# A mixture that ends with one half of its tokens: last experts reordered, queries by halves, four places for the down weights

**Profiler page.** How to read it: one execution, slowest core, us unless ns; L and a number is a source line. 1 busy time by engine, 2 the same in 40 slices (tenths; PEclk the granted TensorE clock), 3 DMA queues, 4 the chain that set the end, 5 groups by cost and what they waited for, 6 DMA issues and landing times.

```text
span 481.1 us, 14427 instructions
## 1 busy us (share of the span) xinstructions
PE 447.8 (93%) x5923; PEld 338.0 (70%) x5938; DVE 323.5 (67%) x754; ACT 229.5 (48%) x531; POOL 165.4 (34%) x263
## 2 busy tenths in 40 slices
PE   7899899989998899999878999999999888999996
PEld 3567666884676456777746787877777656899886
DVE  6887457654675799888736955545543568688785
ACT  1435663303356341667776424444443447556651
POOL 4446522343374211888550212112210320121191
PEclk9999989999999999999999999999999999999999
DMA  8990006430000000000010211122212202124221
GB/s 276 343 193 7 25 1 211 144 117 25 3 5 3 1 1 1 4 5 3 3 46 0 78 35 56 57 67 59 56 46 68 68 2 84 31 82 145 102 59 52
DMA packets 29473, 30.81 MB, mean 64 GB/s; under 512 B 2256, under 2 KB 25312, under 8 KB 29408
## 3 DMA queue, kind: packets, MB, share of 16 engines
q1 hardware_dynamic: 28240, 28.22, 20.4%
q10 hardware_dynamic: 1168, 1.66, 1.2%
HBM read 29.29 MB, written 0.59 MB: 62 GB/s over the span
## 4 chain that ended last, share of the span: by engine, by line
PE 71%; issue 9%; POOL 8%; DVE 5%; ACT 4%; DMA 2%; SPq 0%; ACTq 0%; POOLq 0%; DVEq 0%
PE psum L624 68%; POOL k_blk L1695 2%; POOL rstd_slot L1753 2%; DMA wT<-in_projections 1%; POOL q_blk L1723 1%; DVE stats L1899 1%; POOL shift_slot L1755 1%; POOL x_tok L1738 1%; POOL w_up_lo L1765 1%; PE psum L1107 1%; DVE x_tok L2115 1%; PE psum L768 1%; POOL rstd L1686 1%; POOL var_slot L1750 1%; PE psum L851 1%
## 5 line engine op out<-in xcount | busy, mean ns | idle before, releaser
L1765 POOL TENSOR_TENSOR w_up_lo<-w_up,w_up_hi 128x512 fp32r<-128x512 f32 (+1 forms) x32 | 38.8, 1215 | 191.6 <-ACT w_up_hi L1428 119.5
L624 PEld LDWEIGHTS psum<-w_dn,hid 128*32 128x32 f32 (+1 forms) x1344 | 79.4, 137 | 11.9 <-issue 6.1
L624 PE MATMUL psum<-w_dn,hid 128*32 128x128 f32 (+1 forms) x1344 | 84.6, 275 | 2.5 <-DMA w_dn<-in_L_ffn_down_proj 0.8
L624 PE MATMUL psum<-xT_hi,w_up_lo 128*128 128x512 f32 x136 | 60.1, 442 | 4.4 <-ACT v_blk L1475 1.4
L1927 DVE TENSOR_REDUCE raw_max<-psum 128x8 f32<-128x512 f32 x64 | 41.2, 685 | 21.0 <-PE psum L624 20.8
L624 PE MATMUL psum<-xT_lo,w_up_hi 128*128 128x512 f32 x136 | 54.3, 399 | 0.0
L624 PE MATMUL psum<-xT_hi,w_up_hi 128*128 128x512 f32 x136 | 54.0, 397 | 0.0
L1405 ACT ACTIVATE probsT<-psum 128x1024 f32<-128x1024 f32 x32 | 32.8, 1024 | 42.0 <-PE psum L624 41.9
L2186 DVE TENSOR_TENSOR hid<-act_out,psum 128x512 f32<-128x512 f32 x28 | 19.2, 687 | 37.2 <-ACT act_out L1575 37.1
L1695 POOL TENSOR_TENSOR k_blk<-kT,const 128x512 f32<-128x512 f32 x24 | 25.3, 1057 | 46.9 <-PE psum L624 39.4
L1942 DVE RECIPROCAL inv_sum<-psum 128x128 f32<-128x128 f32 x32 | 30.4, 951 | 12.4 <-PE psum L624 12.4
(11 more groups left out here) (238 smaller groups left out, 926.4 us busy)
## 6 DMA issues: line engine op xcount, KB each, us to landing
comb_row<-combine SPq DMA_DIRECT2D x17, 512.0 KB, 4.2
v_blk<-in_value_zeros SPq DMA_DIRECT2D x2, 2048.0 KB, 18.4
w_up<-in_L_ffn_w SPq DMA_DIRECT2D x32, 128.0 KB, 2.2
w_dn<-in_L_ffn_w SPq DMA_DIRECT2D x16, 128.0 KB, 2.2
w_up<-in_L_ffn_mlp_w SPq DMA_DIRECT2D x8, 256.0 KB, 2.7
hid<-in_ctx SPq DMA_DIRECT2D x2, 512.0 KB, 16.1
w_up<-in_L_ffn_gate_up_proj SPq DMA_DIRECT2D x8, 128.0 KB, 2.4
w_dn<-in_L_ffn_mlp_w SPq DMA_DIRECT2D x8, 128.0 KB, 2.2
```

The costliest lines, as they stand in the source:

```text
L624: return nc.tensor.matmul(o, l, r, start=start, stop=stop)
L1765: pool.tensor_tensor(w_up_lo[:, slot, 0:m], w_up[:, slot, 0:m], w_up_hi[:, slot, 0:m].bitcast(F32), ALU.subtract).then_inc(w_lo_ready[f], 1)
```

**Old kernel.**

| what | value |
|---|---|
| time, median of 3 runs | 485.97 us |
| the profiled execution's own time | 482.92 us |
| its span in the trace | 481.1 us |
| TensorE (PE) busy | 447.8 us, 93% |
| VectorE (DVE) busy | 323.5 us, 67% |
| ScalarE (ACT) busy | 229.5 us, 48% |
| GpSimd (POOL) busy | 165.4 us, 34% |
| mean granted TensorE clock | 0.996 |
| first mixture's last down product begins to norm and projection | about 102 to 117 us of the span |
| end of the chosen experts | about 370 to 379 us of the span |

**Computes.**

```python
x = x + tanh(g_xattn[0]) * L0_xattn(layernorm(x), ctx, ctx, mask, ...)
x = x + tanh(g_ffn[0])   * L0_ffn(layernorm(x), ...)      # first mixture: 8 experts, all dense
x = x + tanh(g_xattn[1]) * L1_xattn(layernorm(x), ctx, ctx, mask, ...)
x = x + tanh(g_ffn[1])   * L1_ffn(layernorm(x), ...)
x = x + tanh(g_xattn[2]) * L2_xattn(layernorm(x), ctx, ctx)
x = x + tanh(g_ffn[2])   * L2_ffn(layernorm(x), ...)      # 16 experts, 32 tokens chosen by each
...
def L0_ffn(hidden, gate_w, gate_up_proj, down_proj):
    # routed: weights of the two best experts of a token, zero for the others
    gate_up = einsum('th,ehq->teq', hidden, gate_up_proj)
    gate, up = split(gate_up, 2, axis=-1)
    expert_outputs = einsum('teq,eqh->teh', silu(gate) * up, down_proj)
    return sum(expert_outputs * routed[:, :, None], axis=1)

def L1_xattn(q, k, v, mask, w_q, b_q, ...):
    query = q @ w_q.T + b_q
    ...
```

**Modification.** The last body of the first mixture takes half 0 of both its experts and then half 1 of both, as the first body does already. The down weights of this mixture get four places instead of two (the second row of each slot, which this mixture left unused, is taken too), each with a semaphore. The last expert's up weights are split one step earlier. The first addition to `x_tok` waits for two steps fewer than the second. Before the second attention TensorE transposes half 0, projects its queries, and then does the same with half 1 (before: both transposes, then both projections), with 15 instead of 20 products of `keep_warm` ahead of it. `scatter` waits for the first copied half of the rows ahead of its first two tiles, and for the second ahead of the other two.

```diff
@@ pair_order
-    first = e == 0 and f != 1
+    first = e == 0 and f != 1 or f == 0 and e == FFN_DENSE[0] // 2 - 1
     return [(k, c) for k in ((0, 2, 1, 3) if first else range(4)) for c in range(FFN_C[f])]
@@ semaphores
+        dn0_loaded = [sem(f"first_mixture_down_loaded_{i}") for i in range(4)]
@@ sync: load_down
+                    elif f == 0:
+                        if e >= 4:
+                            sp.wait_ge(down_psum, pair0 + finished(f, e - 4))
                     elif e - 2 < FFN_DENSE[f]:
                         sp.wait_ge(down_psum, pair0 + finished(f, e - 2))
...
-                        sp.dma_start(dn[:, 0, :], a["L0_ffn_down_proj"][e, :, :]).then_inc(dn_loaded[slot], 16)
+                        sp.dma_start(dn[:, e // 2 % 2, :], a["L0_ffn_down_proj"][e, :, :]).then_inc(dn0_loaded[e % 4], 16)
@@ tensor: transposes_of_x
-                    keep_warm(((20, 0), (17, 7))[n == 7][half], 2 if n == 7 else 0)
+                    keep_warm(((15, 0), (17, 7))[n == 7][half], 2 if n == 7 else 0)
                     if n == 2:
-                        pe.wait_ge(out_added, 2)
+                        pe.wait_ge(out_added, half + 1)
@@ tensor: down
-                        pe.wait_ge(dn_loaded[slot], 16 * (exp0 // 2 + 1 + e))
+                        if f == 0:
+                            pe.wait_ge(dn0_loaded[2 * (e % 2) + slot], 16 * (e // 2 + 1))
+                        else:
+                            pe.wait_ge(dn_loaded[slot], 16 * (exp0 // 2 - FFN_E[0] // 2 + 1 + e))
...
-                                 w_dn[:, slot, c, :], start=False, stop=stop and i == 3)
+                                 w_dn[:, slot, e % 2 if f == 0 else c, :], start=False, stop=stop and i == 3)
@@ tensor: scatter
-                pe.wait_ge(rows_copied, 2 * pair + 2)
                 pe.wait_ge(pickT_ready, pair + 1)
                 for k in range(4):
+                    if k % 2 == 0:
+                        pe.wait_ge(rows_copied, 2 * pair + 1 + k // 2)
@@ tensor: normed_and_projected
                 for half in range(2):
                     transposes_of_x(n, x_norm, half)
-                for half in range(2):
                     pe.wait_ge(xT_ready, NT * n + 4 * half + 4)
                     for w in weights:
                         project(w, xT, half)
@@ scalar: body of ffn
+                        if f == 0 and last and j == 0:
+                            split_up(f, e, 1)
...
-                        elif ej == SPLIT_UP_AT[f] and not (last and slot):
+                        elif ej == SPLIT_UP_AT[f] and not (last and (slot or f == 0)):
                             split_up(f, e + slot, 1 - slot)
@@ vector: end of ffn
-                        dve.wait_ge(down_psum, pair0 + per * FFN_E[f] - chunks * (1 - half))
+                        dve.wait_ge(down_psum, pair0 + per * FFN_E[f] - (2 if f == 0 else 1) * chunks * (1 - half))
```

More of the change, by code:

```diff
@@ L1081, in chosen_down @@
                     for slot in range(2):
-                        pe.wait_ge(dn_loaded[slot], 16 * (states[1][1] // 2 + 2 + pair))
+                        pe.wait_ge(dn_loaded[slot], 16 * (states[1][1] // 2 - FFN_E[0] // 2 + 2 + pair))
                     pe.wait_ge(s_product_ready, 4 * pair + 4)
```

**Effect.** The changed kernel takes 483.24 us (median of 20 runs, 481.27 to 486.04); the kernel before, timed beside it, 485.31 us (20 runs). Medians count every execution, while a ratio and its interval leave out executions in a slow state (more than 1.5% above the kernel's fastest), so a ratio need not be that of the medians beside it. Timed a second time, on one chip with the kernel before, it came to 0.9997 (0.9964 to 1.0029), which decides nothing. The profiled span is 479.8 us (481.1 before).

The account below looks back on a forecast made before the run. TensorE was taken as the limit until the first mixture's last products, then one chain through VectorE, GpSimd and ScalarE. Net 1.0 us plus 0.55 us, about 1.55 us less, gave 484.4 us; range 483.5 to 485.2.

Parts of the forecast that it names:

- The addition of half 0 comes 1.9 us earlier: End of first mixture: without the wait for the last expert's weights, half 0 closes at 105.76, its addition 1.9 us earlier.
- The shorter warm-up loses nothing: Before the second attention: the shorter warm-up ends just before the first normed half, with no loss seen in it.
- the way to a slower kernel: Second attention's start: five fewer warm-up products let TensorE's clock fall; 2.5 us of work at half clock gives 486.9 us; slower 0.05.
- The new order of the queries gives 0.9 us back: Second attention's queries: half 0's projection delays half 1's transposes; half 1's copy comes some 0.9 us later than a plain shift.
- Half of the last scatter runs under the copy, 0.55 us: Second mixture: half of the last scatter's 1.23 us runs during ScalarE's 0.59 us copy of rows, worth about 0.55 us.
- Earlier scatters: Second mixture: only the last scatter waits for the rows' copy; the ones ahead of it do not wait.
- The sum: Whole kernel: net 1.0 us before the second attention plus 0.55 us in the second mixture, about 1.55 us less.

**Why the prediction was wrong in its range, and where its steps held.**

The main cause of the shorter time is that half 0 of the first mixture is closed before anything waits for the last expert's weights. From the last SiLU of the mixture to VectorE's first addition it takes 5.92 us, 8.06 before. With two places for the weights and the new order of the last experts it takes 7.58 us, because the load, 2.23 us in the chain of waits, then stands ahead of half 0's last product; with four places and the old order it takes 6.80 us. Of the 2.14 us, 0.24 are a shorter weighting on VectorE, 1.02 come from the four places and 0.88 from the order on top of them. Without the places the order shows no gain of its own: half 0 still closes one product behind the load, and the 0.48 us are that weighting and a wait for the load of 2.23 us in place of 2.47, which stays unexplained.

- "The addition of half 0 comes 1.9 us earlier": it started at 105.81, not 107.71, 1.90 us. Counted from the last SiLU it is 2.14 us. The other 0.24 us was not foreseen: VectorE's first weighting behind that SiLU took 0.69 us in the chain, 0.93 before (the section on the hardware). In the span it is hidden by luck, since the changed kernel came to that SiLU 0.24 us later (99.89 against 99.65).
- "The shorter warm-up loses nothing": its products end before the first normed half, and TensorE waits 0.55 us for it. The granted clock stayed at 1.00 from 100 to 126 us of the span, so the way to a slower kernel that the prediction named, a falling clock behind the shorter warm-up, did not come about in the profiled execution.
- "The new order of the queries gives 0.9 us back": it gave 0.95 us back. From the first addition to the first mask product it takes 10.64 us before and 11.59 us after; with both halves transposed first and all else of the change kept it takes 10.64 again. On one chip that kernel was 1.04 to 1.65 us faster than the changed one at four mean clocks and 0.10 us at a fifth, with one to seven executions each. This part of the change is a loss.
- "Half of the last scatter runs under the copy, 0.55 us": 0.44 us, from 1.89 to 1.45 us between the start of the last copy of rows and the addition. The half that is left still takes 0.79 us to its release, where the whole took 1.23; that is more than half. Earlier scatters gained nothing: the stretch from the first mask product of the second attention to that copy is 258.32 us before and 258.36 after.
- The sum was 1.55 us, and the traces give 2.14 - 0.95 + 0.44 = 1.63 us. That they lie so close is partly luck: the unforeseen 0.24 us of the weighting outweighs the 0.05 and 0.11 us by which the other terms fell short.

The step that failed is the value that the sum starts from, and with it the range. The prediction took its 1.55 us from 485.97 us, the median of three runs that agreed within 0.25 us, and laid 483.5 to 485.2 around the 484.4 that came out, which allowed for errors of the terms alone. Beside the changed kernel the kernel before measured 485.31 us, 0.66 us less, in twenty runs from 483.25 to 489.5; 1.55 us below that is 483.76, inside the range. The rest of the miss of 1.16 us is the difference of the medians, 2.07 us and not 1.55, of which the traces explain 0.08. The changed kernel's own runs went from 481.27 to 486.04, so a range of 1.7 us was narrower than what one kernel's executions do, and a second set of twelve had its median at 484.05, inside it.

In the traces such differences stand where TensorE's granted clock fell, in stretches that the change doesn't touch. So the first timing gave a fall of 0.49% and the second, on another set of executions, 0.03%; the two intervals share 0.9964 to 0.9974, and 1.63 us is 0.9966. That the traced 1.63 us is the whole effect on the time is the reading that fits both, but no timing shows it by itself: at the same mean clock the changed kernel was only 0.3 to 1.2 us faster in that second timing. On another chip, with only the scatter's old wait put back (1.19 us by the traces), it was 1.18, 1.05 and 0.91 us faster at three mean clocks and 0.13 us slower at a fourth. How much of that is chance stays open. So does whether a change moves the falls: with the old order of the last experts and four places all twelve executions had a mean clock of 0.992 or less, while three of the changed kernel's first twenty had 1.0.

**What to carry to other kernels.**

A reordering that finishes one half first needs the operands that it pulls forward: here the order alone showed no gain of its own, because half 0 still closed one product behind a load. Room to load earlier was worth 1.02 us, and the order on top of it 0.88. Work put ahead of another half's transposes can cost if it isn't ready first: here half 0's copy was done 0.11 us after half 1's norm (112.69 against 112.58), so the early projection only stood in the way. Where a kernel's executions spread by some us, cut the traces at landmarks and compare stretch by stretch; here stretches of the same code repeated to 0.1 us where the clock held, while twelve timed runs left intervals of 1.6 to 2.1 us either way.

**What the runs showed of the hardware.**

**The clock falls in different places from one execution to the next.** Three kernels, the kernel before, the changed one and the changed one with both halves transposed ahead of both projections, have the same code here. Busy time of the engines between 60 and 72 us of the span (us; PE, PEld, DVE, ACT, POOL busy with counts; then the granted clock of TensorE, DMA share and GB/s). Before:

```profile
60.00:64.00 4.00, 3.16 (x16) 2.01 (x16) 0.80 (x2) 3.01 (x11) 2.47 (x5) 1.00 0.01 4
64.00:68.00 4.00, 4.00 (x13) 2.97 (x12) 3.63 (x9) 3.47 (x6) 0.60 (x1) 0.63 0.01 4
```

Changed:

```profile
64.00:68.00 4.00, 4.00 (x12) 3.22 (x13) 3.44 (x8) 3.67 (x6) 0.81 (x1) 0.57 0.01 4
```

Both halves transposed first:

```profile
64.00:68.00 4.00, 4.00 (x42) 3.21 (x44) 3.38 (x8) 3.97 (x7) 0.89 (x1) 1.00 0.02 4
68.00:72.00 4.00, 3.15 (x22) 2.14 (x18) 3.43 (x11) 1.31 (x4) 0.21 (x1) 1.00 0.00 0
```

TensorE was busy 3.16 of 4 us ahead of the fall, and much the same (3.13) where none came. Under the fall the up products of the first mixture's first steps start 0.43 us apart, not 0.23, the lower of the two levels of 1.2 and 2.4 GHz. It costs little here: the last SiLU of the mixture starts at 99.65 to 99.90 us in the four traces whose one fall ahead of it is this one and at 99.54 and 99.58 in the two without, as TensorE at full clock then waits for VectorE (0.63 and 0.22 us ahead of its next products in one of them). The Trainium skill, "TensorE: Matmul & The Clock Gate", section "Part 1: The HAM clock gate", says that a gate passes all or half of the clock according to how busy the array has lately been; the two spacings agree with two levels, and no run here shows what decides.

It costs more elsewhere. First the kernel with four places and the old order of the last experts, in the router ahead of the sparse mixture, and then the changed kernel in the same stretch:

```profile
248.00:252.00 4.00, 2.15 (x9) 0.99 (x7) 0.31 (x1) 2.92 (x10) 1.44 (x4) 1.00 0.18 55
252.00:256.00 4.00, 4.00 (x15) 3.29 (x13) 0.00 (x0) 2.63 (x5) 0.00 (x0) 0.54 0.00 0
256.00:260.00 4.00, 4.00 (x15) 3.61 (x15) 0.89 (x2) 0.00 (x0) 0.00 (x0) 0.50 0.00 0
260.00:264.00 4.00, 2.69 (x7) 1.69 (x6) 2.67 (x8) 3.20 (x4) 0.00 (x0) 0.50 0.00 0
```

```profile
252.00:256.00 4.00, 4.00 (x27) 3.37 (x25) 0.89 (x2) 1.73 (x4) 0.00 (x0) 1.00 0.00 0
256.00:260.00 4.00, 2.70 (x12) 2.17 (x12) 3.35 (x13) 3.94 (x5) 0.00 (x0) 1.00 0.00 0
```

From the first mask product of the second attention to ScalarE's last copy of rows it takes 263.20 us there and 258.36 in the changed kernel; the profile shows this fall as the only one in that stretch, and the changed kernel has none in it. With both halves transposed first the clock was 0.67 from 410 to 415 us of the span (1.00 in the changed kernel), and from VectorE's addition behind that copy to the end it took 104.17 us, 1.58 more than in the changed kernel. The other jumps stand at falls too: the changed kernel's second profile had a fall between 236 and 244 us of the span that its first one lacks, and was 1.03 us longer from that mask product to that copy (259.39 us); so was the kernel with two places (259.40 us), with 0.57 from 240 to 244. With the scatter's old wait put back the clock was 0.50 from 56 to 60 and 0.67 from 68 to 72 us, and the last SiLU started at 102.44, not 99.89. With the old order of the last experts it was 0.62 from 420 to 424 us, and the last stretch took 104.15 us.

**Beside GpSimd, VectorE's weighting took 0.24 us longer.** In the kernel before, the three key blocks for the second attention ran on GpSimd into VectorE's first weighting behind the last SiLU:

```profile
97.78 3.48 POOL L1695 TENSOR_TENSOR k_blk<-kT,const 128x512 f32<-128x512 f32 x3
...
100.88 3.92 DVE L2053 TENSOR_TENSOR hid<-hid,comb_row 128x512 f32<-128x512 f32 x6
```

In the changed kernel the up weights of the last expert are split one step earlier, the key blocks follow earlier too, and they end (99.23) before the six weightings begin, which then take 3.69 us and not 3.92:

```profile
95.74 3.49 POOL L1704 TENSOR_TENSOR k_blk<-kT,const 128x512 f32<-128x512 f32 x3
```

With only the scatter's old wait put back the key blocks end 1.85 us before the weightings, and these take 3.69 us as well. No run undoes the earlier split alone, so that the overlap is the cause is argued from rows. Those of the kernel before, one instruction each:

```profile
97.78 1.03 POOL L1695 TENSOR_TENSOR k_blk<-kT,const 128x512 f32<-128x512 f32 x1
98.61 0.75 DVE L2053 TENSOR_TENSOR hid<-hid,comb_row 128x512 f32<-128x512 f32 x1
98.77 1.48 POOL L1695 TENSOR_TENSOR k_blk<-kT,const 128x512 f32<-128x512 f32 x1
...
100.22 1.03 POOL L1695 TENSOR_TENSOR k_blk<-kT,const 128x512 f32<-128x512 f32 x1
100.88 0.92 DVE L2053 TENSOR_TENSOR hid<-hid,comb_row 128x512 f32<-128x512 f32 x1
```

A weighting takes 0.68 us and a key block 1.03 when nothing is in the way. The weighting at 98.61 meets the end of the first key block and takes 0.07 us more; the second key block begins inside that weighting and takes 0.45 us more; the weighting at 100.88 meets the third key block and takes 0.24 us more. In each of the three the later one is done as if it had begun 0.13 or 0.14 us before the recorded end of the earlier one (an estimate from these rows), which fits each waiting for the instruction that it met. The Trainium skill, "SBUF — State Buffer", section "Who interferes with whom", says that a VectorE instruction with both inputs in SBUF contends with GpSimd's reads. The traces agree in that the weighting (both inputs in SBUF) varies from 0.68 to 1.02 us and the product with PSUM beside it from 0.68 to 0.69. The section also says that the lock on the shared ports is exclusive, and the rows above agree with that. Not every pair waits, though: a weighting at 96.32 in the kernel before, inside a GpSimd instruction of 3.31 us that scales the context in SBUF (94.49 to 97.80), took 0.68 us; there the measurement goes against the page.
